# Straight turns in a new order, and an output projection in two 64-column tiles

### Which function is being tuned?

```python
def shift_tokens(t):
    a, s = jnp.split(t, 2, -1)
    s = jnp.pad(s, ((0, 0), (1, 0), (0, 0)))[:, :-1]
    return jnp.concatenate([a, s], -1)

def attn_layer(x, Wqkv, qs, ksc, Wo):                   # 16 heads of 64
    q, k, v = split(x @ Wqkv)                           # 128 -> 3 * 1024
    q, k = l2norm(q) * qs, l2norm(k) * ksc              # then rotary
    out = local_attention(q, k, v)                      # softmax over 32 keys
    return out @ Wo                                     # 1024 -> 128

def ffn_layer(x, g, bln, W1, b1, W2, b2):
    xn = layernorm(x) * g + bln
    a, gate = jnp.split(xn @ W1 + b1, 2, -1)            # 2 * 341
    return a * jax.nn.gelu(gate) @ W2 + b2

x = x + ref_ffn(cond(x, label, ...), ...)
# in ref_ffn, six times:
x = attn_layer(shift_tokens(x), ...) + x
x = ffn_layer(shift_tokens(x), ...) + x
```

### What was edited?

All turns are now straight code: the loop, its register counters and its conditional blocks are gone, and each turn's waits are constants. On each engine the calls in a turn stand in a new order. The output projection writes 33 columns a sample, the upper 64 features one column later, by two matmuls of 64 weight columns and 132 moving columns in place of each one of 128 by 128; `oT` has a zero column on each side of a sample. The attention is then added to `x` by one VectorE instruction over 128 partitions in place of two over 64. The layer norm's centring comes from TensorE, with the identity less the mean matrix as weights, and ScalarE copies it out in place of VectorE's subtraction.

```diff
-                for it in range(START):
+                for it in range(TURNS + 2):
                     turn(it)
-                with nc.Fori(START, TURNS, engines=bass.OrderedEngineSet([pe.engine]), hint_back_edge=True) as it:
-                    turn(it)
-                turn(TURNS)
-                turn(TURNS + 1)
# (the same for ScalarE, GpSimd and VectorE)

# TensorE
-        oT = sbuf(ctx, "oT", [P, HP, TILE])
+        oT = sbuf(ctx, "oT", [P, HP, TB, SEQ + 2])
                     for hp in range(HP):
-                        last = nc.tensor.matmul(psum[:, X0 + b, 0:TILE], wout_sb[:, hp, :], oT[:, hp, :],
-                                                start=hp == 0, stop=hp == HP - 1)
+                        for rows, first in HALVES:
+                            last = nc.tensor.matmul(psum[rows, X0 + b, 0:TB * (SEQ + 1)], wout_sb[:, hp, rows],
+                                                    oT[:, hp, :, 1 - first:SEQ + 2 - first],
+                                                    start=hp == 0, stop=hp == HP - 1, skip_group_check=True)
...
-                    nc.tensor.matmul(psum[:, X0 + b, :], mean_w[:, :], group_of(it)[:, :, 0:SEQ], start=True,
+                    nc.tensor.matmul(psum[:, X0 + b, :], centre_w[:, :], group_of(it)[:, :, 0:SEQ], start=True,
                                      stop=True).then_inc(x_full[b], 1)
# TensorE's order in a tile's slot, conditions left out
-  project 0, transpose_qk 0, project 1, attend 0, transpose_qk 1, attend 1, project 2, (mean_x),
-  transpose_qk 2, project 4, project 5, transpose_qk 3, project 3, (ffn_up 0), (mean_square),
-  score, (ffn_up 1), project_out, (ffn_down)
+  project 0, project 1, transpose_qk 1, transpose_qk 0, attend 0, attend 1, transpose_qk 2, (mean_x),
+  transpose_qk 3, project 2, project 4, project 3, (ffn_up 0), project 5, score, (mean_square),
+  (ffn_up 1), project_out, (ffn_down)

# VectorE
-                    t = tile_of(m)
-                    for rows, first in HALVES:
-                        own = t[rows, :, first:first + SEQ]
-                        last = nc.vector.tensor_tensor(own, samples(psum[rows, X0 + b, 0:TILE]), own, ALU.add)
-                    last.then_inc(x_free[b], 1)
+                    own = tile_of(m)[:, :, 0:SEQ + 1]
+                    y = psum[:, X0 + b, 0:TB * (SEQ + 1)].rearrange("p (b s) -> p b s", s=SEQ + 1)
+                    nc.vector.tensor_tensor(own, y, own, ALU.add).then_inc(x_free[b], 1)
-  rotary 0, rotary 1, sum_exp, (centre), rotary 2, sum_squares 0, rotary 3, transpose_p, (gate),
-  subtract_max, sum_squares 1, guard_sums, add_attention, (add_ffn)
+  rotary 0, rotary 1, sum_squares 0, rotary 2, rotary 3, sum_squares 1, transpose_p, (gate),
+  subtract_max, add_attention, guard_sums, sum_exp, (add_ffn)

# ScalarE
+                def centre(it):
+                    ...
+                    nc.scalar.copy(xc[:, :], psum[:, X0 + b, :]).then_inc(x_free[b], 1)
# exponentials goes from the end of a slot to the start of the next one, next_shift behind square 2,
# take_qkT 1 ahead of square 1 and of take_qkT 0

# GpSimd
-  refine_norms, divide_sums, multiply_norms 0, shift_lo, swapped_add 0, multiply_norms 1, swapped_add 1
+  refine_norms, swapped_add 0, shift_lo, multiply_norms 1, multiply_norms 0, swapped_add 1, divide_sums
```

More of the change, by code:

```diff
@@ L92, in layer_of, with second_turn_of_layer, last_turn_of_layer @@
     return layer if isinstance(layer, int) else layer.with_bounds(min_val=0, max_val=LAYERS - 1)
[L95 to L114, removed]
+def second_turn_of_layer(it):
+    return it < TURNS and it % GROUPS == 1
+def last_turn_of_layer(it):
+    return it < TURNS - 1 and it % GROUPS == GROUPS - 1
 class Ring:
@@ L143, in a_ring_keys @@
     for j in range(GT):
-        keys += [("qkv", j, 0), ("qkv", j, 1), ("att", j, 0), ("att", j, 1), ("qkv", j, 2), ("qkv", j, 4), ("qkv", j, 5), ("qkv", j, 3)]
+        keys += [("qkv", j, 0), ("qkv", j, 1), ("att", j, 0), ("att", j, 1), ("qkv", j, 2), ("qkv", j, 4), ("qkv", j, 3)]
         if j == 2:
             keys += [("up", j, c) for c in range(3)]
+        keys += [("qkv", j, 5)]
         if j == 3:
@@ L156, in x_ring_keys @@
     for j in range(GT):
-        keys += [("qkT", j, 0), ("qkT", j, 1)]
+        keys += [("qkT", j, 1), ("qkT", j, 0), ("qkT", j, 2)]
         if j == 0:
             keys += [("mean", j, 0)]
-        keys += [("qkT", j, 2), ("qkT", j, 3)]
+        keys += [("qkT", j, 3)]
         if j == 0:
@@ L186, in build @@
         mean_w = sbuf(root, "mean_w", [P, P])
+        centre_w = sbuf(root, "centre_w", [P, P])
         base = sbuf(root, "base", [P, 4, HD])
@@ L558, in experts @@
                                 prepared(nc.vector.tensor_copy(ident_bf[:, :], ident_sb[:, :]))
+                                prepared(nc.vector.tensor_tensor(centre_w[:, :], ident_sb[:, :], mean_w[:, :], ALU.subtract))
                                 prepared(nc.vector.tensor_copy(
@@ L574, in _ @@
                     nc.vector.memset(x[64:128, :, 0:1], 0.0)
+                    nc.vector.memset(x[0:64, :, SEQ:SEQ + 1], 0.0)
                     dve.wait_ge(small_loaded, 48)
@@ L710, in project @@
                     pe.wait_ge(a_free[b], a_ring.nth(("qkv", j, c), it) - 1)
-                    if c == 5 and runs(it, j, AT_LAG):
+                    if c == 3 and runs(it, j, AT_LAG):
                         pe.wait_ge(oT_high_done, n - AT_LAG + 1)
@@ L841, in turn @@
                             project(it, j, 0)
+                            project(it, j, 1)
                         if runs(it, j, QK_LAG):
+                            transpose_qk(it, j, 1)
                             transpose_qk(it, j, 0)
-                        if runs(it, j, 0):
-                            project(it, j, 1)
                         if runs(it, j, AT_LAG):
                             attend(it, j, 0)
+                            attend(it, j, 1)
                         if runs(it, j, QK_LAG):
[L849 to L853, removed]
+                            transpose_qk(it, j, 2)
                         if j == 0 and has_ffn(it):
@@ L856, in turn @@
                         if runs(it, j, QK_LAG):
[L857 to L861, removed]
                             transpose_qk(it, j, 3)
                         if runs(it, j, 0):
+                            project(it, j, 2)
+                            project(it, j, 4)
                             project(it, j, 3)
@@ L866, in turn @@
                             ffn_up(it, j, 0)
+                        if runs(it, j, 0):
+                            project(it, j, 5)
+                        if runs(it, j, QK_LAG):
+                            score(it, j)
                         if j == 0 and has_ffn(it):
                             mean_square(it)
-                        if runs(it, j, QK_LAG):
-                            score(it, j)
                         if j == 3 and has_ffn(it):
@@ L890, in split_w1 @@
                     act.wait_ge(w1_loaded, (layer + 1) * 16)
-                    if not isinstance(it, int):
+                    if it >= GROUPS:
                         key = ("up", 3, 5)
@@ L911, in take_qkT @@
                     m = it * GT + j - QK_LAG
-                    if f == 0:
+                    if f == 1:
                         act.wait_ge(scores_done, known(m))
@@ L957, in take_oT @@
                     bank = (S0, a_ring.bank(("att", j, 0)))[f]
-                    nc.scalar.copy(oT[:, :, 64 * f:64 * f + 64].rearrange("p h (o t) -> p o h t", t=SEQ),
+                    nc.scalar.copy(oT[:, :, 2 * f:2 * f + 2, 1:SEQ + 1].rearrange("p h o t -> p o h t"),
                                    psum[:, bank:bank + 2, 0:HP * SEQ].rearrange("p o (h t) -> p o h t", t=SEQ)
@@ L972, in exponentials @@
                 def exponentials(it, j):
-                    m = it * GT + j - QK_LAG
+                    m = it * GT + j - P_LAG
                     act.wait_ge(s_done, known(m + 1))
@@ L984, in gelus @@
                     nc.scalar.preload_act_table_set(LN_EXP_SET)
+                def centre(it):
+                    key = ("mean", 0, 0)
+                    b = x_ring.bank(key)
+                    act.wait_ge(x_full[b], x_ring.nth(key, it))
+                    nc.scalar.copy(xc[:, :], psum[:, X0 + b, :]).then_inc(x_free[b], 1)
                 def square_centred(it):
@@ L992, in turn @@
                     for j in range(GT):
+                        if j == 1 and has_ffn(it):
+                            deviation(it)
+                        if j == 2 and has_ffn(it):
+                            normalized_high(it)
+                        if j == 1 and has_ffn(it):
+                            take_parameters(it)
+                        if runs(it, j, P_LAG):
+                            exponentials(it, j)
                         if runs(it, j, 0):
                             square(it, j, 0)
-                            next_shift(it, j)
```

(101 more changed lines are left out.)

### What does the profiler show before the change?

One profiled execution on the slowest core, in us unless ns is written; L12 is line 12 of the kernel. 1 busy time (PEld: TensorE's weight loads), 2 busy tenths in 40 slices (PEclk: granted clock), 3 DMA queues, 4 the chain that ended last, 5 costly groups with the idle time before them and its releaser, 6 DMA issues. The chain is left out here.

```text
span 3168.5 us, 149079 instructions
## 1 busy us (share of the span) xinstructions
PE 2987.8 (94%) x61920; PEld 2328.1 (73%) x61920; DVE 2569.2 (81%) x4192; ACT 2011.9 (63%) x3915; POOL 2340.4 (74%) x2485
## 2 busy tenths in 40 slices
PE   8999799999999999999999999999999999999995
PEld 6777577777777776777777777777777777777774
DVE  6666688888888888888888888888888888888883
ACT  4444467666676676666766766666667676676663
POOL 2222498888787887887877878887788887788881
PEclk9999899999999999999999999999999999999997
DMA  3000000000000000000000000000000000000000
GB/s 118 0 0 0 20 8 3 3 3 3 10 30 3 3 3 3 10 29 3 3 3 3 10 30 3 3 3 3 24 16 3 3 3 10 5 3 3 3 3 28
DMA packets 9143, 33.23 MB, mean 10 GB/s; under 512 B 1310, under 2 KB 3100, under 8 KB 7708
## 3 DMA queue, kind: packets, MB, share of 16 engines
q1 hardware_dynamic: 8172, 24.23, 2.2%
q10 hardware_dynamic: 432, 0.26, 0.0%
HBM read 22.39 MB, written 2.10 MB: 8 GB/s over the span
## 5 line engine op out<-in xcount | busy, mean ns | idle before, releaser
L1097 POOL TENSOR_TENSOR rcos<-rcos,rsin 128x512 f32<-128x512 f32 x768 | 967.2, 1283 | 6.2 <-DVE rsin L1167 6.0
L1105 POOL TENSOR_TENSOR rcos<-rcos,rn 128x1024 f32<-128x1024 f32 x384 | 732.2, 1907 | 0.2
L1167 DVE TENSOR_TENSOR rcos<-psum,tab 128x512 f32<-128x512 f32 x768 | 530.8, 691 | 220.0 <-ACT sq L903 110.1
L903 ACT ACTIVATE sq<-psum 128x512 f32<-128x512 f32 x768 | 459.1, 598 | 326.4 <-PE psum L715 305.3
L713 PE MATMUL psum<-wqkv_hi,xs_hi 128*128 128x512 f32 x1152 | 544.0, 472 | 27.9 <-DVE wqkv_lo L232 9.0
L1167 DVE TENSOR_TENSOR rsin<-psum,tab 128x512 f32<-128x512 f32 x768 | 522.9, 681 | 0.0
L725 PE MATMUL psum<-ident_sb,rcos 128*128 128x128 f32 x3072 | 474.5, 277 | 0.8 <-DVE x L1209 0.7
L1174 DVE TENSOR_REDUCE ss<-sq 128x16 f32<-128x1024 f32 x384 | 464.2, 1209 | 0.0
L715 PE MATMUL psum<-wqkv_hi,xs_lo 128*128 128x512 f32 x1152 | 459.7, 399 | 0.0
L714 PE MATMUL psum<-wqkv_lo,xs_hi 128*128 128x512 f32 x1152 | 457.1, 397 | 0.0
L725 PEld LDWEIGHTS psum<-ident_sb,rcos 128*128 128x128 f32 x3072 | 370.5, 141 | 109.4 <-issue 29.7
(11 more groups left out here) (118 smaller groups left out, 5094.3 us busy)
## 6 DMA issues: line engine op xcount, KB each, us to landing
wqkv_sb<-wqkv_dram SPq DMA_DIRECT2D x6, 1536.0 KB, 6.3
wout_sb<-wout_dram SPq DMA_DIRECT2D x6, 512.0 KB, 3.6
out_dram<-xin SPq DMA_DIRECT2D x8, 256.0 KB, 2.0
w_sb<-w_dram SPq DMA_DIRECT2D x6, 341.0 KB, 6.5
xin<-xT_in_dram SPq DMA_DIRECT2D x1, 1792.0 KB, 11.4
w_raw<-wi_dram SPq DMA_DIRECT2D x5, 256.0 KB, 2.7
w_raw<-wo_dram SPq DMA_DIRECT2D x5, 256.0 KB, 3.0
w_sb<-w_dram SPq DMA_DIRECT2D x6, 128.0 KB
```

The source lines that it names most:

```text
L903: nc.scalar.activation(sq[:, c, :], psum[:, b, :], ACT.Square).then_inc(sq_done, 1)
L1097: last = nc.gpsimd.tensor_tensor(c[:, :, own], c[:, :, own], s[:, :, other], ALU.add)
L1105: nc.gpsimd.tensor_tensor(t, t, rn[:, (j - 1) % 2, HEADS * qk:HEADS * (qk + 1)].unsqueeze(2).to_broadcast([P, HEADS, HD]), ALU.mult).then_ ...
L1167: last = nc.vector.tensor_tensor(dst.rearrange("p (h e) -> p h e", e=HD), src, tab[:, t:t + 1, :].to_broadcast([P, 8, HD]), ALU.mult)
```

### How fast was the old version?

| | before |
|---|---|
| median of 3 timed runs | 3175.47 us (3173.91 to 3175.68) |
| the profiled execution | 3170.64 us, its span 3168.5 us |
| granted TensorE clock, mean | 0.985 |
| PE busy | 2987.8 us (94%) |
| PEld busy | 2328.1 us (73%) |
| DVE busy | 2569.2 us (81%) |
| POOL busy | 2340.4 us (74%) |
| ACT busy | 2011.9 us (63%) |
| PE busy from 500 to 1100 us | 576.21 of 600 us |
| DVE, ACT, POOL busy there | 510.68, 403.09, 490.76 us |

### What did the forecast say?

TensorE was taken to bound the layers, 96% busy. Savings of 56, 24 and 44 us less 50 added make 74 us less, 3101 us, set at 3110 for new VectorE waits; range 3035 to 3195.

### What happened to the run time?

The kernel now needs 3.2% more time.

| | before | after |
|---|---|---|
| median of the timed runs | 3174.69 us (4 runs) | 3278.57 us (3272.72 to 3281.26, 4 runs) |
| ratio, 95% interval | | 1.0325 [1.0307, 1.0343] |
| span of the profiled execution | 3168.5 us | 3279.5 us |

A forecast was written before the change was run, and what follows sets the result against it.

The forecast's parts named there:

- the wait called issue ahead of the output projection: TensorE's wait before the output projection, 16.3 us in 800, laid to register arithmetic and fetching around waits; removing it saves 56 us.
- Order: Four transposes ahead of a second attention product: placing both products side by side saves 0.23 us a tile, 192 times, 44 us.
- The wait for the feed-forward add: The attention product's wait for the feed-forward add, about 24 us in all, should mostly go, as the product comes later.
- The projection: Output projection on TensorE: wider moving columns add about 12 us, doubled instructions at most 38 us, 50 us added together.
- The 2.06 us that the prediction started from: Output projection's time per tile before the change, from 395.7 us in 192 tiles.
- about 0.93: Assumed ns a moving column for a whole-array matmul, against 0.39 for small tiled products that overlap.
- the rival that I named as the strongest: Output projection's two 64-column halves do not overlap, costing 1.9 to 2.0 us a tile, some 375 us; chance about 15%.

### Why was the prediction wrong?

The prediction was 3110 us, 3035 to 3195, faster with 0.68. Measured 3278.57 us against 3174.69, slower by 3.25%. In what follows, "idle inside groups" is TensorE's idle time between two matmuls of the same line of the kernel, where no semaphore is waited for, and all sums over a stretch are from 500 to 2900 us of the execution.

- **The main cause: straight turns make TensorE wait for its own instructions.** Made alone, that part took the kernel from 3176.5 to 3310.1 us, +134 us; taken back alone from the changed kernel, it gave 3164.7 us in place of 3278.6, -114 us. Instructions come in packets of 256. Short matmuls, such as the 256 loads and matmuls of one tile's scores in 1.3 us, use up a packet before TensorE can go on with the next one, and it stops: at one stop of 2.2 us in the scores the packet was used up at 1816.2 us, the next one landed at 1816.9 and TensorE went on at 1818.4. In the straight kernels every stop of over 0.3 us inside a group is at the same position of the packet (112 of 112 in the changed one). Two straight kernels with the same turns that differ only in where turns start in a packet took 3140.9 and 3281.1 us.
- **The step that failed: straight code removes "the wait called issue ahead of the output projection", 56 us, and costs nothing itself.** The prediction laid the wait to "register arithmetic and fetching around the waits". It was an instruction fetch, but not around a wait: 40.5 of the 44.6 us in that group were in the middle of it, in 42 stops of about 1 us after 7 of its 16 instructions, where no wait and no register instruction stands. I had read the total of the waits and not where in the group they were. A fetch stays in straight code, and moves: TensorE's waits for issue went from 49 us to 151 us, not to zero.
- **The clock was left out.** Of 35 stretches at the lower clock in the changed kernel, 34 began during a stop of over 1 us or within 2 us behind one. It spent 133 us of the 2400 at 1.2 GHz in place of 31. The work done there takes up to twice as long, so this added at most 51 us by my estimate, (133 - 31) / 2. With 96 us more idle inside groups it makes up to 147 us in that stretch; the rest of the change gave some back.
- **Order, 44 us saved by putting the halves of the attention product side by side: the saving came, but elsewhere, and larger.** A tile's four groups of transposes and two halves of the product took 0.36, 0.79, 0.59, 0.79, 0.35 and 0.36 us before, 3.24 in all; in the new order 0.96, 1.42 and 0.85, 3.23 in all. What the product gained, slower transposes took. The saving is at the projections of q, k and v, which the prediction didn't name. A tile's 18 matmuls took 4.85 us from start to start in five groups of 3 and 6, and 4.34 in two groups of 6 and 12 (medians in the kernel before and in the changed one with the loop kept): 0.5 us a tile, near 98 us in 192 tiles. With straight turns and the old order put back the kernel took 3370.3 us, 92 more.
- **The wait for the feed-forward add, 24 us to go:** 20.8 us before, 12.1 after. It went down by less than half.
- **The projection, 50 us added: right in kind, too large.** 1.78 us from its start to the next group's before (median of the turns from 500 to 1100 us), 1.95 after, 0.17 us in each of 192 tiles, 33 us. With the old projection put back in the changed kernel it took 3252.3 us, 26 less, of which a part may be the code's new place in the packets. The 2.06 us that the prediction started from is busy time, which runs past the start of the next group and takes in stretches at the lower clock; its "about 0.93" ns a column for the whole array stands in no row, and 1.78 us over 16 of 128 columns is 0.87. The two column halves overlap, and the rival that I named as the strongest, 3480 us, did not happen.
- **With the loop kept, order and projection together gained 12 us, 0.3%.** The prediction's terms for these two add up to 18 us (24 and 44 less 50). That it is near is luck: against the 98 us saved at the projections stand 33 us of the output projection and longer scores, 6.44 us a turn in place of 5.09 (mean of 32 turns), mostly by two fetch stops a turn of 0.6 us that the kernel before did not have there. The rest of this sum is not worked out.

The Trainium skill, page "Runtime: NRT & Kernel Launch", section "Instruction fetch mechanics", says that a taken branch forces a fetch of the target, where this isn't in the two pages at hand, and that this is one reason why kernels prefer full unrolling. Here the measurement differs: the hardware loop is 114 us faster than the same turns written out, and at its first matmul of a turn the kernel before waited for issue for 0.2 us at most. Why the loop does well is settled in part. Its boundaries stand at the same places in each turn, and in the kernel before only one of them brings a stop, outside the scores, which is luck. But in the changed kernel with the loop two of them stand in the scores, and a stop there costs 0.6 us, against 1.9 us in straight code. Whether the hint at the loop's back edge brings packets earlier was not tried.

### What carries over to other kernels?

Idle time for "issue" in the middle of a group of one line, where no semaphore can be waited for, may be instruction fetch: count the engine's instructions, and see whether the stops keep one position modulo 256, in a loop counted from its start. A kernel that issues short matmuls by the hundred in a microsecond can stop there, and unrolling it, or an edit that moves its code, can change its time by several per cent with the same work: 134 us of 3176 here by unrolling, and 140 us by moving the start of straight turns. Compare variants only with that in mind. Making a turn a whole number of packets and choosing its start gave 3140.9 us here, against 3163.8 of the loop, with one score product a tile left out.

### What did the runs show of the hardware?

- From a request for an instruction packet to the matmul that had waited for it, 2.15 to 2.98 us in the straight kernels' stops, of which the transfer itself is 0.9 to 1.5 us and the time from its landing to the matmul 1.1 to 1.6 us.
- In a hardware loop of 2618 instructions a turn, all 42 stops were at instruction 958 to 962 of the turn; in straight turns of 2576, which is 10 packets of 256 and 16, the place moved by 16 each turn.
- Two matmuls of 128 rows and 64 columns overlap on TensorE: 32 instructions over 132 columns take 1.95 us, 16 over 128 columns and the full width 1.78 us.
- With the old order the best straight turn with all the work, 54.95 us, is shorter than the loop's best, 55.6 us.
